# A graph network over 200,000 edges: normalisation ahead of the edge work, and one gather in 54 as 128 single-row transfers of SyncE

## The diff under test

At the start, SyncE loads x first and the destinations and types behind it, while ScalarE's queue loads the sources. VectorE does the statistics of all chunks first, then the indices, then spans, codes and keys; the spans are turned by TensorE and stored by SyncE as rows, where GpSimd stored them from columns; the weights of the last stage are prepared at the end. The edge lists get buffers of their own beside `rows`.

In the layers, in each odd group but the last (28 a layer) GpSimd leaves out the last of the 27 gathers. SyncE fetches those 128 rows into `far_rows`, each by a transfer of its own whose row number it has loaded into a register, 32 numbers at a time. It may start when the group two before has used the buffer. TensorE takes the ninth triple in one of two branches, with or without `far_rows`. The root product moves from behind the ninth triple to behind the eighth, and the load of the node tile from SyncE to ScalarE.

```diff
-META = 12
+META = 13
 XC = 6
 XCHUNKS = 8
 LN_EPS = 1e-5
 LOG_EPS = 1e-8
-assert TRIPLES == FULL_TRIPLES + 2 and 0 < TAIL < TE and BLOCKS == FULL_BLOCKS + 1 and TILES == XC * XCHUNKS + 1
+
+FETCHED = GROUPS // 2 - 1
+HALF = P // 2
+LOADS = 32
...
+        far_src = sb("far_src", [1, FETCHED * P], i32)
+        far_idx = sb("far_idx", [1, FETCHED * P], mybir.dt.uint16)
+        far_rows = sb("far_rows", [P, D], fp32)
...
-            sp.dma_start(w_raw[:, :, :], ffn_w.rearrange("(h p) k -> p h k", p=P)).then_inc(ffn_loaded, 16)
-
-            sp.wait_ge(pads_set, 4)
-            full = FULL_BLOCKS * P * TE
-            rest = FULL_TRIPLES - FULL_BLOCKS * P
-            for to, of in ((src_raw, src), (dst_raw, dst), (type_raw, etype)):
-                sp.dma_start(to[:, 0:FULL_BLOCKS, :], of[0:full].rearrange("(b p e) -> p b e", p=P, e=TE)).then_inc(edges_loaded, 16)
-                sp.dma_start(to[0:rest, FULL_BLOCKS, :], of[full:FULL_TRIPLES * TE].rearrange("(p e) -> p e", e=TE)).then_inc(edges_loaded, 16)
-                sp.dma_start(to[rest:rest + 1, FULL_BLOCKS, 0:TAIL], of[FULL_TRIPLES * TE:E].unsqueeze(0)).then_inc(edges_loaded, 16)
-                if to is not type_raw:
-
-                    sp.dma_start(to[rest:rest + 1, FULL_BLOCKS, TAIL:TE], of[E - (TE - TAIL):E].unsqueeze(0)).then_inc(edges_loaded, 16)
-                    sp.dma_start(to[rest + 1:rest + 2, FULL_BLOCKS, :], of[E - TE:E].unsqueeze(0)).then_inc(edges_loaded, 16)
             for c, (lo, hi) in enumerate(x_chunks):
                 end = min(hi, TILES - 1)
                 sp.dma_start(x_in[:, lo:end, :], x_full[:, lo:end, :]).then_inc(x_loaded[c], 16)
+            sp.wait_ge(x_padded, 1)
             sp.dma_start(x_in[0:LAST_ROWS, TILES - 1, :], x[(TILES - 1) * P:N, :]).then_inc(x_loaded[-1], 16)
+            sp.wait_ge(edges_padded, 2)
+            for to, of in ((dst_raw, dst), (type_raw, etype)):
+                sp.dma_start(to[:, 0:FULL_BLOCKS, :], of[0:FULL_EDGES].rearrange("(b p e) -> p b e", p=P, e=TE)).then_inc(edges_loaded, 16)
+                sp.dma_start(to[0:REST, FULL_BLOCKS, :], of[FULL_EDGES:FULL_TRIPLES * TE].rearrange("(p e) -> p e", e=TE)).then_inc(edges_loaded, 16)
+                sp.dma_start(to[REST:REST + 1, FULL_BLOCKS, 0:TAIL], of[FULL_TRIPLES * TE:E].unsqueeze(0)).then_inc(edges_loaded, 16)
+
+            sp.dma_start(dst_raw[REST:REST + 1, FULL_BLOCKS, TAIL:TE], dst[E - (TE - TAIL):E].unsqueeze(0)).then_inc(edges_loaded, 16)
+            sp.dma_start(dst_raw[REST + 1:REST + 2, FULL_BLOCKS, :], dst[E - TE:E].unsqueeze(0)).then_inc(edges_loaded, 16)
+            sp.dma_start(w_raw[:, :, :], ffn_w.rearrange("(h p) k -> p h k", p=P)).then_inc(ffn_loaded, 16)
+            full_groups = src[0:(GROUPS - 2) * TPG * TE].rearrange("(g e) -> g e", e=TPG * TE)
+            sp.dma_start(far_src[:, :].rearrange("o (g e) -> o g e", e=P),
+                         full_groups[1::2, TPG * TE - P:TPG * TE].unsqueeze(0)).then_inc(far_src_loaded, 16)
...
+            sp.wait_ge(span_taken, 1)
+            sp.dma_start(span_dram.rearrange("m (b p) -> (m b) p", p=P), span_rows[:, :]).then_inc(span_stored, 16)
+
+            sp.wait_ge(turned, 11)
+            load_weights(0)
+            sp.wait_ge(span_stored, 16)
+            for m in range(2):
...
 
-            sp.wait_ge(turned, 10)
-            load_weights(0)
-
+            sp.wait_ge(far_idx_ready, 1)
             for layer in range(L):
                 if layer == 0:
                     sp.wait_ge(first_stored, 16 * XCHUNKS)
                 else:
+                    sp.wait_ge(out_ready, layer * GROUPS)
                     sp.wait_ge(stored, 16 * TILES * layer + 16)
-
-                def load_tile(g, tile):
-                    sp.wait_ge(xT_ps_ready, layer * GROUPS + g + 1)
+                    load_weights(layer)
+                with sp.Fori(0, FETCHED) as i:
+
+                    sp.wait_ge(onehot_ready, i * (2 * TPG) + (layer * TRIPLES + AHEAD))
                     sp.sem_inc(sp_mark, 1)
-                    sp.dma_start(x_tile[:, :], tables[layer % 2][ds(tile * P, P), :]).then_inc(x_tile_loaded, 16)
-
-                with sp.Fori(0, TILES) as g:
-                    load_tile(g, g)
-                with sp.Fori(TILES, GROUPS) as g:
-                    load_tile(g, TILES - 1)
-                if layer < L - 1:
-                    sp.wait_ge(out_ready, (layer + 1) * GROUPS)
-                    sp.wait_ge(stored, 16 * TILES * (layer + 1) + 16)
-                    load_weights(layer + 1)
+                    for q in range(P // LOADS):
+                        _, nodes = nc.values_load_multi_w_load_instructions(
+                            far_idx[0:1, ds(i * P + q * LOADS, LOADS)], engines=[SP], min_val=0, max_val=N - 1,
+                            skip_runtime_bounds_check_because="sources are nodes")
+                        for m in range(LOADS):
+                            p = q * LOADS + m
+                            sp.dma_start(far_rows[p:p + 1, :].rearrange("o (a b) -> o a b", a=2),
+                                         tables[layer % 2][ds(nodes[m], 1), :].rearrange("o (a b) -> o a b", a=2)
+                                         ).then_inc(far_fetched[layer][p // HALF], 16)
...
-                        for j in range(CH):
+                        for j in range(CH - 1 if g % 2 and k == TPG - 1 else CH):
...
-            def products(to, hot, k):
+            def products(to, hot, k, far=False):
 
                 for h in range(KH):
                     for j in range(CH):
                         s = (k * CH + j) * D + h * P
-                        last = nc.tensor.matmul(to[:, h, :], rows[:, s:s + P], hot[:, j, :], start=(j == 0), stop=(j == CH - 1))
+                        of = far_rows[:, h * P:(h + 1) * P] if far and j == CH - 1 else rows[:, s:s + P]
+                        last = nc.tensor.matmul(to[:, h, :], of, hot[:, j, :], start=(j == 0), stop=(j == CH - 1))
                 return last
...
                     pe.wait_ge(onehot_ready, n + 1)
+                    pe.wait_ge(agg_added, n + 1)
+                    pe.sem_inc(pe_mark, 1)
                     if k < TPG - 1:
                         pe.wait_ge(gathered[k], gg * (16 * CH) + 16 * CH)
+                        pe.sem_inc(pe_mark, 1)
+                        products(seg[k % 3], onehot[:, k % AHEAD, :, :], k).then_inc(seg_ready, 1)
+                        extra_products(layer, k, more)
                     else:
 
-                        with pe.If(g < GROUPS - 1):
-                            pe.wait_ge(gathered[k], g * (16 * CH) + (layer * (GROUPS - 1) * (16 * CH) + 16 * CH))
+                        before = layer * 16 * ((GROUPS - 1) * CH - FETCHED)
+                        with pe.If((g & 1) > 0):
+
+                            with pe.If(g < GROUPS - 1):
+                                pe.wait_ge(gathered[k], g * (16 * CH - 8) + (before + 16 * CH - 8))
+                                for h in range(2):
+                                    pe.wait_ge(far_fetched[layer][h], g * (8 * HALF) + 8 * HALF)
+                                pe.sem_inc(pe_mark, 1)
+                            products(seg[k % 3], onehot[:, k % AHEAD, :, :], k, True).then_inc(seg_ready, 1)
+                            extra_products(layer, k, more, True)
                             pe.sem_inc(pe_mark, 1)
-                    pe.wait_ge(agg_added, n + 1)
-                    pe.sem_inc(pe_mark, 1)
-                    products(seg[k % 3], onehot[:, k % AHEAD, :, :], k).then_inc(seg_ready, 1)
-                    extra_products(layer, k, more)
+                        with pe.Else():
+                            pe.wait_ge(gathered[k], g * (16 * CH - 8) + (before + 16 * CH))
+                            pe.sem_inc(pe_mark, 1)
+                            products(seg[k % 3], onehot[:, k % AHEAD, :, :], k).then_inc(seg_ready, 1)
+                            extra_products(layer, k, more)
+                            pe.sem_inc(pe_mark, 1)
                     if k == TPG // 2:
-                        turn(gg)
-                pe.wait_ge(root_loaded, 16 * (layer + 1))
-                pe.wait_ge(xT_ready, gg + 1)
-                pe.sem_inc(pe_mark, 1)
-                for h in range(KH):
-                    last = nc.tensor.matmul(root_ps, xT[:, h, :], wroot[:, h, :], start=(h == 0), stop=(h == KH - 1))
-                last.then_inc(root_ready, 1)
+                        turn(layer, g)
+                    if k == TPG - 2:
+                        pe.wait_ge(root_loaded, 16 * (layer + 1))
+                        pe.wait_ge(xT_ready, gg + 1)
+                        pe.sem_inc(pe_mark, 1)
+                        for h in range(KH):
+                            last = nc.tensor.matmul(root_ps, xT[:, h, :], wroot[:, h, :], start=(h == 0), stop=(h == KH - 1))
+                        last.then_inc(root_ready, 1)
...
+            pe.wait_ge(src_ready, 1)
+            turn_edges(src_f, 0)
```

(144 more changed lines are left out.)

82 lines of the change are left out of this document (22 added, 60 removed).

## The computation

```python
def _L0_gnn_ref(x, edge_index, edge_type, W_rel, W_root, bias):
    N, E, D, R, L = (6250, 31250, 256, 8, 3)
    src, dst = (edge_index[0], edge_index[1])
    for l in range(n_layers):
        xr = jnp.einsum('nd,rde->rne', x, W_rel[l])
        msg = xr[edge_type, src]
        agg = jax.ops.segment_sum(msg, dst, num_segments=x.shape[0])
        x = jax.nn.relu(agg + x @ W_root[l] + bias[l])
    return x
...
def _L0_ffn_ref(x, weight, bias):
    log_x = jnp.log(jnp.abs(xf) + EPS)
    x_sign = jnp.sign(xf)
    ...
    acc = jnp.einsum('mk,nk->mn', jnp.exp(log_x - mx), jnp.exp(log_w - mw))
    log_out = jnp.log(acc) + mx + mw.T
    out_sign = jnp.sign(jnp.einsum('mk,nk->mn', x_sign, w_sign))
    out = out_sign * jnp.exp(log_out) + bias
...
edge_index = jnp.stack([src, dst])
x = x + _L0_gnn_ref(_layernorm(x, axis=-1), edge_index, edge_type_8, ...)
x = x + _L0_ffn_ref(_layernorm(x, axis=-1)[None], ...)[0]
return x
```

## Where the time went without the edit

| | |
|---|---|
| measured time, median of 3 | 8729.43 us (8720.89 to 8733.69) |
| the profiled execution: its own time | 8742.44 us |
| the profiled execution: span | 8740.4 us |
| PE busy (matmul) | 5135.0 us, 59% |
| PEld busy (weight load) | 4405.5 us, 50% |
| POOL busy | 4464.8 us, 51% |
| DVE busy | 1906.5 us, 22% |
| ACT busy | 633.9 us, 7% |
| software queue (the gathers) | 614.91 MB, 24.3% of 16 DMA engines |
| chain that ended last | PE 33%, another core or an unknown queue 27%, issue 22%, DVEq 9%, DVE 8% |

### Profiler output for the unedited kernel

One profiled execution on the slowest core, in us unless ns is written; L12 is line 12 of the kernel. 1 busy time (PEld: TensorE's weight loads), 2 busy tenths in 40 slices (PEclk: granted clock), 3 DMA queues, 4 the chain that ended last, 5 costly groups with the idle time before them and its releaser, 6 DMA issues.

```text
span 8740.4 us, 92210 instructions
## 1 busy us (share of the span) xinstructions
PE 5135.0 (59%) x25951; PEld 4405.5 (50%) x25952; DVE 1906.5 (22%) x4692; ACT 633.9 (7%) x866; POOL 4464.8 (51%) x4719
## 2 busy tenths in 40 slices
PE   3656655666665556566566556555555555555555
PEld 3555555555555555555555555444544444444444
DVE  3211211211211112112112111222222222222222
ACT  2000000000000000000000000000000000000000
POOL 4555555555555555555555555444444444444443
PEclk8777777777767777777777777667766777776667
DMA  5222222222222222222222222222222222222221
GB/s 146 79 82 81 79 82 81 79 83 81 78 83 86 81 81 79 83 81 79 83 81 79 83 81 78 81 70 71 72 70 71 71 71 72 71 71 71 71 71 54
DMA packets 300939, 687.22 MB, mean 79 GB/s; under 512 B 81772, under 2 KB 150705, under 8 KB 300882
## 3 DMA queue, kind: packets, MB, share of 16 engines
q0 software_dynamic: 225200, 614.91, 24.3%
q1 hardware_dynamic: 47422, 46.01, 1.8%
q10 hardware_dynamic: 28260, 25.77, 0.9%
HBM read 660.68 MB, written 25.68 MB: 79 GB/s over the span
## 4 chain that ended last, share of the span: by engine, by line
PE 33%; another core or an unknown queue 27%; issue 22%; DVEq 9%; DVE 8%; ACT 1%; DMA 0%; POOL 0%; SPq 0%; ACTq 0%; POOLq 0%
PE bank L380 16%; PE bank L440 13%; DVE onehot L717 3%; PE bank L432 3%; DVEq L769 2%; DVE agg L783 1%; PE bank L493 1%; DVEq L773 1%; DVEq L772 1%; DVEq L774 1%; DVEq L802 1%; DVEq L801 1%; PE bank L489 0%; DVE acc L797 0%
## 5 line engine op out<-in xcount | busy, mean ns | idle before, releaser
L364 POOL DMA_INDIRECT rows<-node_table,idx x4689 | 4453.8, 950 | 4192.0 <-DVE onehot L717 2767.1
L380 PE MATMUL bank<-onehot,rows 128*128 128x128 f32 x18792 | 2948.1, 319 | 2560.5 <-issue 1425.6
L380 PEld LDWEIGHTS bank<-onehot,rows 128*128 128x128 f32 x18792 | 2760.1, 231 | 2657.5 <-issue 2648.2
L440 PE MATMUL bank<-wrel,agg 128*128 128x256 f32 x5568 | 1626.5, 463 | 426.9 <-issue 426.9
L440 PEld LDWEIGHTS bank<-wrel,agg 128*128 128x128 f32 x5568 | 1316.7, 240 | 797.0 <-issue 552.0
L783 DVE TENSOR_TENSOR agg<-bank,agg 128x256 f32 x1566 | 657.7, 420 | 4685.6 <-remote 2884.0
L717 DVE TENSOR_TENSOR onehot<-bank,key 128x384 f32<-128x384 f32 x1569 | 863.0, 550 | 3.5 <-issue 3.4
L547 ACT COPY agg<-zero_col 128x2304 f32<-128x2304 f32 x174 | 367.3, 2111 | 5814.6 <-PE bank L440 3522.2
L432 PE MATMUL bank<-wroot,xT 128*128 128x256 f32 x696 | 381.2, 627 | 272.6 <-issue 260.4
L796 DVE SCALAR_TENSOR_TENSOR acc<-bank,in_first,acc 128x256 f32 x174 | 84.2, 484 | 1865.5 <-PE bank L440 1121.0
L432 PEld LDWEIGHTS bank<-wroot,xT 128*128 128x128 f32 x696 | 197.1, 296 | 452.8 <-issue 442.7
(11 more groups left out here) (130 smaller groups left out, 636.1 us busy)
## 6 DMA issues: line engine op xcount, KB each, us to landing
rows<-node_table,idx POOLq DMA_INDIRECT x4689
x_tile<-node_table SPq DMA_DIRECT2D x174, 128.0 KB
node_table<-new_x ACTq DMA_DIRECT2D x98, 128.0 KB, 1.7
x_in<-in_x_dram SPq DMA_DIRECT2D x8, 768.0 KB, 11.0
wrel<-in_L_gnn_W_rel_dram SPq DMA_DIRECT2D x6, 1024.0 KB
xres<-in_x_dram ACTq DMA_DIRECT2D x48, 128.0 KB
out_dram<-res ACTq DMA_DIRECT2D x48, 128.0 KB
node_table<-x_in SPq DMA_DIRECT2D x7, 768.0 KB, 3.8
```

The source lines that it names most:

```text
L364: pool.indirect_dma_start(rows[:, s:s + D], None, tables[layer % 2], bass.IndirectOffsetOnAxis(ap=idx[:, g * TPG + k, j:j + 1], axis=0),). ...
L380: last = nc.tensor.matmul(to[:, h, :], rows[:, s:s + P], hot[:, j, :], start=(j == 0), stop=(j == CH - 1))
L440: last = nc.tensor.matmul(out_ps, agg[:, h, r, 0:P], wrel[:, h, r * D:(r + 1) * D], start=(r == 0 and h == 0), stop=(r == R - 1 and h == K ...
```

## Expected

The prediction took a ring of waits, with neither TensorE nor GpSimd full, to set each group's length; only the beginning counted, 8729 - 20 = 8709 us, range 8540 to 9220.

## On the chip

Run time went up by 21.3%.

| | before | after |
|---|---|---|
| measured time, median | 8726.71 us (8720.89 to 8733.69, 8 runs) | 10586.62 us (10565.45 to 10601.71, 8 runs) |
| ratio | | 1.2127, interval 1.2114 to 1.214 |
| span of the profiled execution | 8740.4 us | 10600.4 us |
| POOL busy | 4464.8 us, 51% | 4364.3 us, 41% |
| PE busy (matmul) | 5135.0 us, 59% | 5068.4 us, 48% |

The kernel became slower by 1860 us, 21%. The last row of the table is worked out from the starts of VectorE's adds in the two traces; its differences, 13.2, 13.4 and 6.0 us, times 57 group lengths a layer make 1860 us, so the loss lies in the groups of all three layers and not at the beginning. It is less than half as large in the third layer, where a group took longer before.

What follows compares the result with a forecast made beforehand.

Steps and rivals of the forecast that it cites:

- The row's price: SyncE's single-row transfers: 0.328 us each, estimated 0.5 us with register loads, 64 us for 128 rows, fitting into 92 us.
- this rival: SyncE's row supply: 0.77 us a row, 99 us for 128, 7 us more per group pair, near 9,300 us; slower 0.38.
- The small changes counted as zero: In the layers' groups: moved root product and branches added around the last triple, each counted as zero.
- The beginning: Kernel start: x loaded ahead of the edges, table some 25 us earlier, first add estimated 20 us earlier.
- The gather that goes: Odd groups: last of nine gathers, 1.25 us, removed ahead of GpSimd's 9.17 us pause; gives the ring of waits nothing.

## Afterwards

### Why the prediction was wrong

The prediction said 8709 us, with 8540 to 9220 as range; the kernel took 10586.62 us, 1.2127 times the time before. The main cause is that SyncE can't supply 128 rows by single transfers within the two groups it has: it takes 121.0 us from set to set where two groups took 94.3 us (112.9 in the third layer), TensorE waits 1975.4 us in all for these rows by the view of waits, and with the transfers alone taken out the kernel took 8907.04 us. That is 1679.6 of the 1860 us lost.

**The row's price (the step that failed).** The prediction took 0.328 us for a transfer from the tile loads of the kernel before, added register loads by estimate to 0.5 us a row, and set 64 us against 92 us. Measured, 128 rows take 115.4 us with the register load ahead of them, 0.90 us a row. The smaller error is the quiet price: the register loads take 6.62 us for 32 numbers, 0.21 us a row, and the two address instructions and the transfer 0.41 us, which makes 0.62 us a row and, as an estimate from these medians, 79 us a set. As the page "Runtime: NRT & Kernel Launch" of the Trainium skill has it (section "Instruction fetch mechanics"), such a load takes about 200 ns a register even in bulk; SyncE's 6622 ns for 32 agree, VectorE's 850 ns for nine places (94 ns each) do not.

The larger term, which the prediction put at nothing, is the pace beside the gathers. Those 79 us would have fitted, and with two thirds of the gathers left out the same code took 86.1 us. In stretches of GpSimd's runs of gathers each instruction of SyncE, also one that only moves a register, takes 0.70 us (1.41 at most), and successive transfers stand 1.02 us apart on average near a gather against 0.43 elsewhere. Even the 115.4 us hold time in which the gathers stood still for SyncE: with the rows fetched for every fourth group only, so that TensorE hardly waits and the gathers go on, a set took 148.1 us, 1.16 us a row. The price of one instruction had been read from the median of a line; what counted was its price in the stretches in which it would run.

The kernel before showed that pace already. Of the 174 tile loads whose median is the 0.328 us, 63 took over 0.6 us, the longest 730 ns, and an instruction of the same line that only moves a register (first line below, ns min/median/max) took up to 687 ns. TensorE shows it too, in a stretch in which GpSimd gathers (the lines behind it, timeline: start us, us):

```profile
L298 SPq MOVE x_tile<-node_table x147: 29/29/687, 86.6 to 8150.3; - x147
...
3043.35 0.29 PEld L380 LDWEIGHTS bank<-onehot,rows 128*128 128x128 f32 x1 [1.82 <-issue]
...
3044.05 0.37 PE L380 MATMUL bank<-onehot,rows 128*128 128x128 f32 x1 [1.03 <-issue]
...
3044.76 0.29 PEld L432 LDWEIGHTS bank<-wroot,xT 128*128 128x128 f32 x1 [1.12 <-issue]
3045.45 0.59 PE L432 MATMUL bank<-wroot,xT 128*128 128x256 f32 x1 [1.03 <-issue]
```

TensorE starts one instruction each 0.70 us here, a weight load or a matmul, with nothing to wait for that the profile shows. That the gathers cause it was tested for SyncE alone. A change that puts some 400 more instructions on an engine beside the same gathers had to count with that.

**What was held against it.** The prediction named SyncE as the way to the slower side, with 99 us for 128 rows, 7 us more for each pair of groups and 9,300 us, and then set the end of its range below that, at 9220. The mechanism of this rival was right, its size not: 115.4 us for 128 rows, and some 27 us more for each pair in the first two layers and 12 in the third. That the transfers load the queues, or slow the others, is not the cause. With fixed row numbers, so with the same 10,752 transfers but a third of SyncE's instructions for them and no loads, the kernel took 8868.18 us in one run; with the rows fetched for every fourth group only 9021.42 us, of which three waits at the heads of the layers are 88 us. The page "Perfetto Trace Analysis" of the Trainium skill (section "What "DMA-bound" means") tells a limit by the issuing engine's sequencer from one by the DMA engines. The trace agrees that this is the former: SPq held 62% of the chain, while the transfers' own queue (q1) took 1.1% of the 16 engines' time.

**The small changes counted as zero.** For the root product and the branches no cost is seen: without the row transfers, and with 16 numbers in each group's record in place of 13, the kernel took 8730.24 us against 8725.69, ratio 1.0006 (0.9996 to 1.0015). As the first add came 7.8 us earlier there, a cost of some 12 us could still hide. But a part of the change that the prediction didn't weigh, one number more in each group's record (the few numbers of a group that VectorE reads into registers, 12 before), cost 176.8 us (8907.04 us with 13 numbers, 8730.24 with 16). VectorE's load of nine numbers from the record took 850 ns with 48 bytes a record, 2072 ns by the median with 52, and 850 again with 64; it stands between two groups, where everything waits for VectorE. In three groups of four it took over 2 us and in the fourth 0.86; records of 52 bytes come back to the same place within 16 bytes every fourth group, so the address within 16 bytes is the likely reason, but the runs show the record's length alone.

**The beginning.** Predicted were 20 us for the first add. The first gather did come 15.8 us earlier, the first add 9.5 us. It no longer comes just behind the first 27 gathers: the last of them starts at 84.05 us and the add at 92.63, as spans, places and ends, which pass through DRAM as before, are now behind the normalisation (SyncE issues the load of the ends at 83.57 us, and VectorE loads its first places at 89.0). Nor is the gain found in the time of the kernel without the row transfers and with the wide record (8730.24 us), though its first add came 7.8 us earlier. In its profiled execution, the slowest of ten, a group of the first two layers takes 0.2 us more than before; why was not followed.

**The gather that goes.** Predicted to be worth nothing, since it lies ahead of a pause of GpSimd. With the rows supplied in time by fixed numbers, 84 gathers less made 8868.18 us in one run against 8890.18 to 8931.52 us in four runs with all gathers, so some 22 to 63 us of the 105 us that they take on GpSimd. With one run on that side the size stays open.

What stays open is by what path a gather slows the issue of other engines. It doesn't need the fetching of SyncE's long loop: with fixed numbers only 0.40 MB of instructions were fetched in place of 3.78 MB, and transfers still stood 0.43 us apart beside gathers and 0.30 elsewhere; with eight row numbers loaded once a layer it was 0.43 MB, 0.82 and 0.34 us.

### What to carry to other kernels

Before work moves to an engine that looks idle, price its instructions in the stretch where they will run, register loads and address arithmetic included, and hold the whole against the deadline of the first one who waits; here 0.33 us by the median became 0.90 us a row. A transfer that needs its address from a register is paid about half in loads and address instructions (0.62 us a row without gathers, 0.30 with fixed numbers): 128 single rows took SyncE 115.4 us, one indirect gather takes GpSimd 1.25 us. When a small table read into registers gets a wider record, measure the load again: one number more cost 1 us in each group.

### What the runs showed of the hardware that was not expected

- In stretches of GpSimd's runs of indirect gathers SyncE's sequencer falls to one instruction in about 0.70 us, register moves included; without gathers a row of three instructions takes 0.41 us.
- A register load of nine 4-byte numbers takes 0.85 us in records of 48 or 64 bytes and 2.07 to 2.2 us in three of four records of 52 bytes; 32 numbers of two bytes take 6.62 us.
- 10,752 transfers of 1 KB beside the gathers show no cost where nobody waits for them: 8868.18 us (one run) with them, 8907.04 without them and with 84 gathers more.
